# A windowed-attention layer with an int8-style gate: V of four chunks at once, mask as a bias on TensorE, and other orders of VectorE and ScalarE

### Which function is being tuned?

```python
xn = layernorm(x)                                   # x: (16, 2048, 1024), float32
q, k, v = [heads(xn @ W.T) for W in (Wq, Wk, Wv)]   # 16 heads of 64
# query i of a 128-row chunk sees keys j of the previous and the own chunk with i+1 <= j <= i+128
scores = where(band & (first chunk: own keys only), q @ k.T / sqrt(64), -inf)
s = (softmax(scores) @ v) @ Wo.T
# FFN: rows of xn and columns of rhs are scaled by absmax / 127 and rounded to int8
g = silu((q_lhs @ q_rhs) * lhs_scale * rhs_scale)
y = x + s * g
```

### What was edited?

It has five parts.

- V of chunks 0 to 3 is computed in one pass over the eight rows of its weights as they come, right after K; before, it was V of chunks 0 and 1 only. V of chunks 4 and 5, the transposes of the quantized rows (TL) and of the FFN weights (TR) take other gaps of chunks 0 to 2.
- In chunks 0 to 2 two matmuls per slot, of the identity with a bias of 0 or -1e30, open the score banks, and the scores are accumulated onto them. The mask multiply on VectorE is left out there, and A waits for the exponential.
- VectorE and ScalarE take their work of the head in another order; Q and K accumulate in another order, and more TR evacuations go to ScalarE.
- The first four chunks of x are loaded whole on one queue (they were in halves on two), and the FFN weights start to load after row 6 of Wv has landed (it was row 4).
- From chunk 3 on, in slot 1, the evacuation of the FFN group stands ahead of the row maximum, not behind it.

```diff
--- before.py
+++ after.py
@@ -22,6 +22,7 @@
 NPRE, NTL = 6, 6
+PE_MASK = (0, 1, 2)
 
@@ -48,15 +49,12 @@
     v, f, o = halves("V", c + 2), halves("F", c - LAG), halves("O", c - LAG)
-    if c == 0:
-        v2, v3 = halves("V", 2), halves("V", 3)
-        return [v2 + halves("TX", 4), v3 + halves("TX", 5), halves("TL", 4, 5), []]
-    if c == 1:
+    if c < 2:
         v4, v5 = halves("V", 4), halves("V", 5)
-        return [v4[:1], v4[1:] + halves("TR", 0, 1), v5[:1], v5[1:] + halves("TR", 2, 3)]
+        return ([halves("TX", 4, 5), v4, halves("TL", 2) + v5[:1], v5[1:] + halves("TL", 3)],
+                [halves("TR", 0), halves("TR", 1) + halves("TL", 4), halves("TR", 2), halves("TR", 3) + halves("TL", 5)])[c]
     if c == 2:
-        return [x[:1] + [("RS", 0, 0)] + halves("TR", 4), x[1:2] + halves("TR", 5), x[2:3] + halves("TR", 6),
-                x[3:] + halves("TR", 7) + [("RS", 0, 1)]]
+        return [x[:1] + halves("TR", 4) + [("RS", 0, 0)], x[1:2] + halves("TR", 5), x[2:3] + halves("TR", 6), x[3:] + halves("TR", 7) + [("RS", 0, 1)]]
     if c == 3:
@@ -78,28 +76,30 @@
     q0, q1, k0, k1 = ks("Q", 0), ks("Q", 1), ks("K", 0), ks("K", 1)
-    v0 = halves("V", 0, 1)
+    v0, v1 = halves("V", 0, 1), halves("V", 2, 3)
     each = lambda gs, steps: [("G", [g], steps) for g in gs]
-    out = one(halves("TX", 0, 1)) + [("G", q0, range(6))] + one(halves("TX", 2, 3))
-    out += each(q0, range(6, 8)) + each(q1, range(8)) + one(halves("TL", 0, 1))
-    out += [("G", k0, range(4)), ("G", k1, range(4))] + each(k0 + k1, range(4, 8))
-    out += one(halves("TL", 2, 3))
-    first = slot_gaps(0)
-    for b, ks in enumerate((range(3), range(3, 6), range(6, 8))):
-        out += [("S", 0, b), ("G", v0, ks)]
-    out += [("A", 0, 0)] + one(first[0]) + [("S", 0, 3), ("A", 0, 1)] + one(first[1]) + [("A", 0, 2)] + one(first[2])
-    for c in range(1, NC):
+    out = one(halves("TX", 0, 1)) + [("G", q0, range(4))] + one(halves("TX", 2, 3))
+    out += [("G", q1, range(4)), ("G", q0 + q1, range(4, 6))] + each(q0 + q1, range(6, 8))
+    out += [("G", k0, range(4)), ("G", k1, range(4))] + each(k0 + k1, range(4, 8)) + one(halves("TL", 0, 1))
+    out += [("G", v0, range(4)), ("G", v1, range(4)), ("G", v0 + v1, range(4, 6))] + each(v0 + v1, range(6, 8))
+    out.insert(-2, ("S", 0, 0))
+    for c in range(NC):
         for b, gap in enumerate(slot_gaps(c)):
-            out += [("S", c, b), ("A", c, b - 1) if b else ("A", c - 1, 3)] + one(gap)
+            if c or b:
+                out.append(("S", c, b))
+                out.append(("A", c, b - 1) if b else ("A", c - 1, 3))
+            out += one(gap)
     return out + [("A", NC - 1, 3)] + one(last_groups())
     k, i, h = g
-    if k in ("TX", "TL") and i >= 4:
+    if k == "TX" and i >= 4 or k == "TL" and i >= 2:
         return "a"
-    if k in ("TX", "TL", "TR"):
+    if k == "TR":
+        return "av"[h == 0 and i >= 6]
+    if k in ("TX", "TL"):
         return "av"[h == 0]
@@ -113,12 +113,13 @@
     mask_h = dram("mask", [128, 256], BF16)
+    bias_h = dram("bias", [128, 256], BF16)
     ident_h = dram("ident", [128, 128], BF16)
     groups = list(dict.fromkeys(g for o in order if o[0] == "G" for g in o[1]))
-    wide = halves("TX", 2, 3) + halves("TL", 0, 1, 2, 3) + [(k, 1, g) for k in "QK" for g in range(4)]
+    wide = halves("TX", 2, 3) + halves("V", 0, 1) + halves("TL", 0, 1) + [(k, 1, g) for k in "QK" for g in range(4)]
     early = [g for g in groups if g in wide]
...
@@ -259,11 +256,11 @@
             for c in range(4):
-                load_half(sync, c, 0)
+                load_x(sync, c)
             landed(sync, "wk5", 0)
             load_x(sync, 5)
-            landed(sync, "wv4", 0)
+            landed(sync, "wv6", 0)
             for i in range(4):
...
@@ -360,7 +355,7 @@
             need(v, "a", ("exp", c, b))
-            if c == 0 and b == 0:
+            if c == 3 and b == 0:
                 landed(v, "lm", 0)
@@ -478,40 +473,25 @@
             evac_v(v, ("Q", 1, 3))
+            for g in range(4):
+                evac_v(v, ("K", 1, g))
             evac_v(v, ("TL", 0, 0))
             evac_v(v, ("TL", 1, 0))
+            bn(v, 4)
+            bn(v, 5)
             ql(v, 2)
             ql(v, 3)
-            bn(v, 4)
-            bn(v, 5)
-            evac_v(v, ("K", 1, 0))
-            evac_v(v, ("K", 1, 1))
             xn(v, 4)
-            evac_v(v, ("K", 1, 2))
-            evac_v(v, ("K", 1, 3))
-            evac_v(v, ("TL", 2, 0))
-            evac_v(v, ("TL", 3, 0))
             xn(v, 5)
             amax(v, 4)
-            msk(v, 0, 0)
             amax(v, 5)
-            msk(v, 0, 1)
-            ql(v, 4)
-            msk(v, 0, 2)
-            ql(v, 5)
-            norm(v, 0, 0)
             rabs(v, 0)
-            rabs(v, 1)
-            norm(v, 0, 1)
-            msk(v, 0, 3)
-            rscale(v, 0)
-            norm(v, 0, 2)
-            rabs(v, 2)
-            extra = {(1, 0): [(rabs, 3), (rscale, 2), (rdiag, 0)], (1, 1): [(rabs, 4)], (1, 2): [(rabs, 5), (rscale, 4)],
-                     (1, 3): [(rabs, 6)], (2, 0): [(rabs, 7), (rscale, 6)], (2, 1): [(rdiag, 1), (bn, 6)],
-                     (2, 3): [(xn, 6)], (3, 0): [(amax, 6)], (3, 1): [(ql, 6)]}
+            early = {(0, 0): [(rabs, 1), (rscale, 0)], (0, 1): [(rabs, 2)], (0, 2): [(rabs, 3), (rscale, 2)], (0, 3): [(rabs, 4)],
+                     (1, 0): [(rabs, 5), (rscale, 4)], (1, 1): [(rabs, 6)], (1, 2): [(rabs, 7), (rscale, 6)]}
+            extra = {(0, 3): [(ql, 4)], (1, 0): [(ql, 5)], (1, 1): [(rdiag, 0)], (1, 3): [(rdiag, 1)], (2, 0): [(bn, 6)],
+                     (2, 2): [(xn, 6)], (3, 0): [(amax, 6)], (3, 1): [(ql, 6)]}
             held, gates = None, []
-            for c in range(1, NC):
+            for c in range(NC):
                 ln = 3 <= c < NC - 4
@@ -521,9 +501,12 @@
                         norm(v, c, b - 1)
-                    else:
+                    elif c:
                         norm(v, c - 1, 3)
-                    msk(v, c, b)
+                    for f, i in early.get((c, b), []):
+                        f(v, i)
+                    if c not in PE_MASK:
+                        msk(v, c, b)
                     if ln and b == 0:
@@ -533,7 +516,6 @@
                         xn(v, c + 4)
-                        amax(v, c + 4)
                     if ln and b == 2:
@@ -543,6 +525,8 @@
                             gates.append(g[1:])
+                    if ln and b == 1:
+                        amax(v, c + 4)
             evac_v(v, held)
@@ -608,8 +592,7 @@
             op(lambda: a.dma_start(ident[:], ident_h[:]), "li", 0, 16)
-            for c in range(4):
-                load_half(a, c, 1)
+            op(lambda: a.dma_start(bias[:], bias_h[:]), "lb", 0, 16)
             op(lambda: a.dma_start(mask[:], mask_h[:]), "lm", 0, 16)
@@ -627,31 +610,24 @@
             qp(a, 3)
+            for g in range(4):
+                ev_qk(a, "K", 0, g)
             evac_a(a, ("TL", 0, 1))
             evac_a(a, ("TL", 1, 1))
-            for g in range(4):
-                ev_qk(a, "K", 0, g)
             cen(a, 4)
-            evac_a(a, ("TL", 2, 1))
-            evac_a(a, ("TL", 3, 1))
+            cen(a, 5)
+            for g in halves("V", 0, 1):
+                evac_a(a, g)
             ex(a, 0, 0)
-            cen(a, 5)
-            qp(a, 4)
-            ex(a, 0, 1)
-            qp(a, 5)
-            ex(a, 0, 2)
-            first = slot_gaps(0)
-            for g in halves("V", 0, 1) + first[0]:
+            for g in halves("V", 2, 3):
                 evac_a(a, g)
-            ex(a, 0, 3)
-            for g in first[1] + first[2]:
-                evac_a(a, g)
-            extra = {(2, 3): [(cen, 6)], (3, 0): [(qp, 6)]}
+            extra = {(0, 1): [(qp, 4)], (0, 2): [(qp, 5)], (2, 2): [(cen, 6)], (3, 0): [(qp, 6)]}
             tanhs = []
-            for c in range(1, NC):
+            for c in range(NC):
                 ln = 3 <= c < NC - 4
                 for b, gap in enumerate(slot_gaps(c)):
-                    ex(a, c, b)
+                    if c or b:
+                        ex(a, c, b)
                     for g in tanhs:
@@ -760,6 +736,13 @@
             todo = []
+            if c in PE_MASK:
+                if c == 0 and b == 0:
+                    landed(t, "lb", 0)
+                for r in range(2):
+                    todo.append(lambda r=r: t.matmul(psc[:, r * 512:(r + 1) * 512], ident[:],
+                                                     view(bias, 0, (0, 2), (1, 256)), start=True, stop=False,
+                                                     skip_group_check=True))
             for m in (2 * b, 2 * b + 1):
@@ -770,12 +753,16 @@
                             psc[:, q0:q0 + 128], kk[rows, m * 256 + ko:m * 256 + ko + 128],
-                            qt[s % 2][rows, m * 256 + o:m * 256 + o + 128], start=True, stop=True))
```

(21 more changed lines are left out.)

### What does the profiler show before the change?

One profiled execution on the slowest core, in us unless ns is written; L12 is line 12 of the kernel. 1 busy time (PEld: TensorE's weight loads), 2 busy tenths in 40 slices (PEclk: granted clock), 3 DMA queues, 4 the chain that ended last, 5 costly groups with the idle time before them and its releaser, 6 DMA issues.

```text
span 729.7 us, 17049 instructions; the slowest of 8 cores (725.6 to 729.7 us)
## 1 busy us (share of the span) xinstructions
PE 669.5 (92%) x5732; PEld 411.9 (56%) x5732; DVE 493.9 (68%) x956; ACT 340.9 (47%) x467; POOL 179.1 (25%) x295
## 2 busy tenths in 40 slices
PE   1997888889999999999999999999999999999987
PEld 0773465456655556665555566665556666556543
DVE  3735687667677667766776677767766776674595
ACT  1525644444445455544445455444555554444441
POOL 4600472122221212222212122222121122211122
PEclk9998999999999999999999999999999999999999
DMA  9997258344444344454443443645436354441143
GB/s 177 139 198 243 66 74 195 59 127 120 130 118 100 89 130 103 116 131 123 125 92 97 131 110 109 130 128 119 101 90 131 101 118 132 88 130 44 38 139 130
DMA packets 108868, 86.14 MB, mean 118 GB/s; under 512 B 91120, under 2 KB 91248, under 8 KB 108784
## 3 DMA queue, kind: packets, MB, share of 16 engines
q1 hardware_dynamic: 103568, 75.51, 40.6%
q0 software_dynamic: 4608, 8.39, 7.8%
q10 hardware_dynamic: 608, 1.15, 0.7%
HBM read 54.62 MB, written 16.78 MB: 98 GB/s over the span
## 4 chain that ended last, share of the span: by engine, by line
PE 41%; DVE 23%; issue 16%; POOL 9%; ACT 5%; DMA 4%; DVEq 1%; POOLq 0%; ACTq 0%; SPq 0%
PE pj L694 32%; DVE sm L310 5%; DVE sm L342 4%; ACT xs L561 4%; PE pj L685 4%; DVE xnr L337 3%; DMA xs<-x 2%; POOL sm L821 2%; POOL sm L825 2%; PE psc L771 2%; DMA wk<-wkt 2%; DVE tt L407 2%; POOL sm L827 2%; DVE ao L383 1%; DVE sm L381 1%
## 5 line engine op out<-in xcount | busy, mean ns | idle before, releaser
L836 POOL TENSOR_TENSOR xr<-tt,xr 128x512 f32<-128x512 f32 x63 | 79.7, 1266 | 402.3 <-DVE sm L381 353.2
L589 ACT ACTIVATE ee<-psc 128x1024 bf16<-128x1024 f32 (+1 forms) x128 | 128.2, 1001 | 99.1 <-PE psc L771 97.0
L694 PE MATMUL pj<-wv,xnt 128*128 128x512 bf16 x512 | 122.6, 384 | 17.5 <-DVE sm L381 16.2
L372 DVE TENSOR_TENSOR ee<-ee,mask_s 128x1024 bf16<-128x1024 bf16 (+1 forms) x128 | 123.9, 968 | 15.2 <-ACT ee L589 9.3
L694 PE MATMUL pj<-qrhs,qlt 128*128 128x512 bf16 x512 | 120.5, 379 | 0.9 <-ACT qrhs L329 0.8
L694 PE MATMUL pj<-wo,aot 128*128 128x512 bf16 x512 | 120.0, 379 | 0.0
L685 PE MATMUL pj<-xnt,wq 128*128 128x256 bf16 x960 | 115.1, 277 | 4.6 <-DVE sm L381 3.8
L685 PE MATMUL pj<-xnt,wk 128*128 128x256 bf16 x960 | 115.5, 277 | 0.3 <-DVE qlt L327 0.3
L685 PEld LDWEIGHTS pj<-xnt,wq 128*128 128x128 bf16 x960 | 93.8, 99 | 23.0 <-issue 5.7
L685 PEld LDWEIGHTS pj<-xnt,wk 128*128 128x128 bf16 x960 | 94.6, 100 | 18.7 <-issue 0.4
L407 DVE TENSOR_TENSOR tt<-pj,gg 128x512 f32<-128x512 f32 x64 | 44.1, 691 | 81.8 <-PE pj L694 78.9
(11 more groups left out here) (106 smaller groups left out, 663.3 us busy)
## 6 DMA issues: line engine op xcount, KB each, us to landing
xr<-x SPq DMA_DIRECT2D x32, 512.0 KB, 4.1
y<-xr SPq DMA_DIRECT2D x31, 512.0 KB, 3.4
xs<-x SPq DMA_DIRECT2D x28, 512.0 KB, 4.4
wq<-wqt POOLq DMA_DIRECT2D x8, 256.0 KB, 7.6
wk<-wkt POOLq DMA_DIRECT2D x8, 256.0 KB, 11.4
wv<-wvt POOLq DMA_DIRECT2D x8, 256.0 KB, 22.2
wo<-wot POOLq DMA_DIRECT2D x8, 256.0 KB, 8.1
gg<-rhst SPq DMA_DIRECT2D x3, 512.0 KB, 5.6
```

What stands on the lines that cost most here:

```text
L372: op(lambda: v.tensor_tensor(a, a, m, ALU.mult), "v", ("mask", c, b))
L589: op(lambda: a.activation(o, i, AF.Exp, scale=0.125), "a", ("exp", c, b))
L694: yield [lambda kc=kc: t.matmul(p[:], src[:, off + kc * step:off + kc * step + 128], w[:, kc * 1024 + j * 512:kc * 1024 + (j + 1) * 512], ...
L836: op(lambda: p.tensor_tensor(r, tt[h], r, ALU.add), "p", ("add", c, h))
```

### How fast was the old version?

| | before |
|---|---|
| median of 3 executions | 730.26 us (729.98 to 731.27) |
| the profiled execution's own time | 731.3 us |
| its span on the slowest core | 729.7 us (the others 725.6 to 729.4) |
| TensorE (PE) busy | 669.5 us, 92% |
| VectorE (DVE) busy | 493.9 us, 68% |
| ScalarE (ACT) busy | 340.9 us, 47% |
| GpSimd (POOL) busy | 179.1 us, 25% |
| mask multiply on VectorE (L372) | 128 times, 968 ns mean |
| maximum on VectorE (L342) | 32 times, 1217 ns mean |
| matmuls of V (L694) | 512 times, 17.5 us of idle time before them |

### Did it help?

The edit saved 4.3% of the run time.

| | before | after |
|---|---|---|
| median | 730.43 us (729.98 to 731.27, 4 executions) | 699.06 us (698.13 to 699.98, 4 executions) |
| ratio | | 0.957, 95% interval 0.955 to 0.959 |
| span of the slowest core | 729.7 us | 698.4 us |
| TensorE busy | 669.5 us, 92% | 668.7 us, 96% |
| VectorE busy | 493.9 us, 68% | 477.0 us, 68% |

The account below looks back on a forecast made before the run. The prediction took the kernel as bound by TensorE from chunk 3 on, busy about 96 of every 100 us. It summed 730.3 - 18 (V group waits) - 6 (head) = 706.3 us, predicting 706 us, range 699 to 716.

Parts of the forecast that it names:

- main term: From chunk 3 on, evacuating the FFN bank before the maximum removes TensorE's waits ahead of V groups: 16 to 20 us, say 18.
- the sum: Whole kernel: 730.3 us less 18 for the V group waits and 6 before chunk 3, giving 706.3 us.
- the 2.8 us of the prediction: From chunk 3 on, the second FFN group's accumulator bank is free about 2.8 us earlier with its evacuation ahead of the maximum.
- The head's term: Before chunk 3: about 9 us in four stretches, against about 5.5 us of bias matmuls; net gain 6 us, between 2 and 10.
- the mask's sign: Chunks 0 to 2: masks leaving VectorE address 1.3 + 1.7 us of TensorE idleness; bias matmuls cost about 5.5 us, partly in idle time.
- TensorE's 3.3 us of idleness at 55 to 60 us: In the head, V of four chunks using weight rows as they arrive addresses 3.3 + 0.8 us idle and about 2.1 us clock loss.
- The feared other side: The later maximum delays rounding and its transpose; 28 chunks each wait some 1 us, giving 738 us; chance of slower 0.03.

Follow-up runs that it names:

- the kernels with copies for transposes: Kernels before and after with all 84 DMA transposes replaced by plain DMA copies of the same tiles, so values differ: 730.6 us before, 697.5 us after.

### Why was the prediction right in its main term and too small in the sum?

**The main cause: a bank held by an instruction ahead of its evacuation.** The prediction put most of the gain on the FFN group that is now evacuated ahead of the row maximum: the first V group of a chunk needs that group's accumulator bank. That is shown twice. The kernel before with this move alone took 707.2 us, 23.1 us of the change's 31.4. And with VectorE's order left as it was and only the bank of V exchanged for that of the output projection, it took 710.4 us. In both, chunks 5 to 28 took 480.7 us in place of 500.6. The move frees the bank earlier than the 2.8 us of the prediction: VectorE starts the evacuation 4.3 us behind the start of the normalization before (302.13 to 306.43 us) and 0.7 us behind it after (305.30 to 306.03). For the time this makes no difference, since a V group waited for less than that, 0.9 us at most. The trace names another instruction as what ended these waits, the reciprocal that VectorE runs right behind the evacuation (it ends at 307.27 us, the evacuation at 307.18). With the banks exchanged the reciprocal is as late (301.33 us) and V runs ahead of it (301.18), so it is the bank that V waited for.

**Its size.** The forecast was 16 to 20 us for the waits of the V groups, each worth its idle time and 0.17 us of lost overlap. By the trace, 23 waits of 16.2 us in all and 23 times 0.17 us make 20.1 us; 19.9 us were measured for the 24 chunks. The sum took 18. The overlap is in the trace: one matmul of 512 columns takes 379 ns, and a group of eight 1.89 us, so that they start every 216 ns. The difference is what a wait destroys. The formulas of the Trainium skill's TensorE: Matmul & The Clock Gate, "Single matmul latency" and "Back-to-back issue gap", give an estimate of 379 ns for one matmul of 512 columns at full clock and of 216 ns from start to start. The trace agrees with both. The same section calls the 216 ns that of an isolated matmul and gives about 131 ns for a sustained stream, which this trace doesn't show.

**The steps that failed.** In the sum, the forecast of 24 us was 18 for the V waits and 6 for the head, before chunk 3. Measured were 19.9 us in chunks 5 to 28, 7.7 in the head, 4.0 in chunks 3 and 4, and -0.3 behind chunk 28. Two steps were wrong:

- Chunks 3 and 4 were put at nothing, and gave 4.0 us. 2.4 us of it was a wait ahead of a Q group in chunk 4 with the same cause as the V waits: that group needs an FFN bank that is evacuated behind a maximum too. With its overlap it is worth 2.6 us. It is gone with the maximum moved (no such row in the trace) and stays with the banks of V and the projection exchanged (2.4 us), which fits most of the 3.2 us between these two runs; chunk 5 starts at 165.1 us in the one and at 168.2 us in the other. The rest, 1.4 us, is smaller waits at the seam of head and steady part: for the mask 3.0 us before and 2.3 after, for ScalarE's evacuation of the FFN weights 0.8 and none, for the exponential 0.8 and 1.2. On the other seven cores that wait for the FFN weights is 2.8 to 3.0 us before, and none has it after; this is why the two chunks gain 6.2 us by the median of the cores. Which part of the new head removes it, no run shows.
- The mask on TensorE was mis-sized, and its sign was wrong. The head's term set 5.5 us of bias matmuls, partly in idle time, against some 3 us of waits for VectorE, so the mask by itself was no gain. With the masks of chunks 0 to 2 put back on VectorE the kernel took 6.8 us more, not less. In these slots TensorE has little other work, so each mask, of up to 1.5 us, lies on the path from the exponential to the product with V: TensorE waited 9.3 us for masks before chunk 3, where with the bias it waited for none. And after that idleness its granted clock was 0.50 for more than ten microseconds. The bias matmuls fell into time that was idle anyway: TensorE was busy for only 1 us more with them.

That the head's 6 us came near the measured 7.7 (4.6 by the median of the cores) is luck: the sum had the mask's sign wrong and the cause of another of its gains.

**A cause that was named wrongly.** The forecast tied TensorE's 3.3 us of idleness at 55 to 60 us, and the low clock behind it, to V, which was to use each row of its weights as it arrives. It was VectorE, and the trace of the kernel before says so:

```profile
54.98 0.88 PE L679 MATMUL pav<-ident_s,qlr 128*128 128x128 bf16 x8 [0.81 <-DVE kt L445]
58.60 1.08 PE L679 MATMUL psc<-ident_s,qlr 128*128 128x128 bf16 x8 [2.74 <-DVE kt L445]
```

These are the transposes of the quantized rows, which wait for K's evacuation. With only VectorE's order put back in the changed kernel (statistics and normalization of chunks 4 and 5 ahead of K's evacuation) and V of four chunks kept, it took 7.4 us more: TensorE waited 1.8 and 2.7 us for K's banks, and then ran at a granted clock of 0.50. The cure is the evacuation of K first; no row shows TensorE waiting for a row of Wv.

**What stays open.** Whether V of four chunks in one pass, by itself, gains anything was not tried, nor were the later start of the FFN weights' load and the other order in which Q and K accumulate. The maximum was moved in the kernel before, but not moved back in the changed one. The rest of the change is worth 9.7 us on top of the moved maximum (707.2 against 697.5 us in the kernels with copies for transposes), with some 3 us of uncertainty from the two executions behind the first number; 9.5 us of it is there when chunk 5 starts (165.1 against 155.6 us). The two parts of the head that were put back one at a time cost 6.8 and 7.4 us, more together than the 9.7 us for all of it, so they don't add up as independent terms.

**The clock.** It fell after idleness. In the run with K evacuated late it is at 0.50 from 55 us on, after 5 us in which TensorE was busy for 1.23 us. In the run with the masks on VectorE it is at 0.50 from 90 us on, after 5 us in which TensorE was busy for 1.99 us. The same page of the Trainium skill has this in "Part 1: The HAM clock gate", which names 1.2 and 2.4 GHz as its levels; the trace agrees, with 0.50 and 1.00.

**The feared other side did not come.** A later maximum was to push the rounding of the rows late. It isn't later: the maximum starts 2.16 us behind the start of the normalization both before and after, because it waits for ScalarE whatever stands ahead of it, and the evacuation only takes half of that wait (0.69 against 1.34 us). The rounding even starts 1 us earlier, 6.1 us behind the normalization in place of 7.1. From chunk 5 to 28 TensorE waits for nothing. The 738 us given for this case isn't the sum of its terms, either: 730.3 - 18 + 28 is 740 us before the bias is paid.

### What carries over to other kernels?

Ask of every accumulator bank which instruction frees it and what stands ahead of that instruction on its engine: one that waits for a third engine anyway can be put behind the evacuation for nothing, and a rotation of banks that gives the tight reader another bank does nearly as well. A wait costs its idle time plus the overlap of two groups, 0.17 us here, and in a stretch with little matmul work it can cost the clock as well. There a multiply on the path between exponential and product can be worth replacing by matmuls on an engine that would be idle, as here, even if their sum looks larger than the waits that are seen. And before a term is put on a cause, read in the trace what ended the idle time: here the rows named K's evacuation, not the weights.

### What did the runs show of the hardware?

In the kernel after, the granted clock of the slowest core was 0.81, between its two levels, with the engine busy (two of the 2 us stretches):

```profile
39.00:41.00 2.00, 2.00 (x18) 1.66 (x16) 0.00 (x0) 0.00 (x0) 0.00 (x0) 0.81 1.10 163
...
73.00:75.00 2.00, 2.00 (x9) 0.86 (x8) 0.53 (x1) 1.08 (x2) 0.18 (x1) 0.81 0.93 342
```

A pass of 16 V matmuls took 4.37 us at 71.4 us, and 3.62 us at a clock of 1.00. The same stretches of the changed kernel with copies for transposes were at 1.00 throughout on its slowest core, so it is not set by the order of the work alone. The kernel before had it too, with a mean of 0.83 from 35 to 45 us. The Trainium skill's TensorE: Matmul & The Clock Gate, "Seeing it yourself", describes a peak-current limiter that takes a whole die to 13/16 (0.8125) once a third core of that die runs dense matmuls. The number agrees with 0.81. That it takes the whole die doesn't agree with this trace: from 65 to 80 us of their own spans cores 6 and 7 had a mean of 0.82 and 0.81, and cores 4 and 5 of the same die 1.00.
